# Gathering the four partial attention sums on the vector engine, and turning four heads at once

## What was changed

A block is no longer copied whole. VectorE copies quarter 0 of the bank (32 partitions) into partition quarter `h % 4` of a new SBUF tile `heads_t`, and then adds quarters 1, 2 and 3 to it, each add waiting for the one before. Transposition and division are done once for four heads, after every fourth head (`turned_with`). The bank of the other heads is free when the last add is done. The products with the zero tile `none`, which cleared the lower quarters for `qb` 0, are gone; the adds take only the written columns of that block instead. A turn may be set one step later than before.

```diff
 
 ST = 2
 BUFS = 3
+TOGETHER = P // 32
 RING = 3 * GT
 DIAG_AT = (0, GW, 2 * GW, 2 * GW - P)
 DIAG_W = 2 * GW + 2 * P
...
     return isinstance(STEPS[u][0], int)
 
 
+def turned_with(h):
+
+    return h % TOGETHER == TOGETHER - 1
+
+
 def block_of(m):
 
     return QB * (m // NP) + QB - 1 - PRODUCTS[m % NP][1]
...
         def product():
             m = ready.pop(0)[1]
             beside[u].append(("V", m))
-            if m % NP in ENDS:
-                turns[block_of(m)] = u + 1
+            if m % NP in ENDS and turned_with(m // NP):
+                turns[block_of(m)] = u + 2
 
         def turn(b):
             beside[u].append(("T", b))
...
         bounded = pool.sb("bounded", [1, 1], I32)
         sums = pool.sb("sums", [P, GT, D + 1])
         osb = [pool.sb(f"osb{u}", [P, GW]) for u in range(2)]
+        heads_t = pool.sb("heads_t", [P, QB, GW])
+        recips = pool.sb("recips", [P, GT, TOGETHER])
         mcol = pool.sb("mcol", [P, NT, QB])
         rowmax = pool.sb("rowmax", [P, NT])
         shift = pool.sb("shift", [P, 2, NT], F32R)
...
                 two = blocks[:, 7:9, :] if part else blocks[:, 0:5:GW // P, :]
                 v.tensor_tensor(two, two, tri.unsqueeze(1).to_broadcast([P, 2, P]), ALU.mult).then_inc(masked, 1)
 
-            def copy(m):
-                n = block_of(m)
+            def gather(m):
+
+                b = block_of(m)
+                h, n = divmod(b, QB)
                 dve.wait_ge(p_free, NP + m + 1)
-                v.tensor_copy(osb[n % 2][:, :], psO[n % 2][:, :]).then_inc(o_ok, 1)
-
-            def divide(h, n):
-
+                bank = psO[b % 2]
+                to = heads_t[32 * (h % TOGETHER):32 * (h % TOGETHER) + 32, n, :]
+                if n == QB - 1:
+                    v.tensor_copy(to, bank[0:32, :]).then_inc(added, 1)
+                    for c in range(1, GT):
+                        dve.wait_ge(added, ADDS * b + c)
+                        part = to[:, c * P:]
+                        v.tensor_tensor(part, part, bank[32 * c:32 * c + 32, c * P:], ALU.add).then_inc(o_ok if c == GT - 1 else added, 1)
+                else:
+                    v.tensor_copy(to, bank[0:32, :]).then_inc(added, 1)
+                    for c in range(1, GT):
+                        dve.wait_ge(added, ADDS * b + c)
+                        v.tensor_tensor(to, to, bank[32 * c:32 * c + 32, :], ALU.add).then_inc(o_ok if c == GT - 1 else added, 1)
+
+            def divide(b):
+
+                h, n = divmod(b, QB)
+                at = QB * (h // TOGETHER) + n
                 qb = QB - 1 - n
-                dve.wait_ge(turned, QB * h + n + 1)
-                parts = psO[n % 2][:, :].rearrange("p (t g d) -> p t d g", t=GT, d=32)[:, :, 0:D + 1, :]
-                v.reduce_sum(sums[:, :, :], parts, AX).then_inc(o_free, 1)
-                dve.wait_ge(o_free, 2 + QB * h + n + 1)
-                v.reciprocal(recip[:, :], sums[:, :, D]).then_inc(recip_ok, 1)
-                dve.wait_ge(recip_ok, QB * h + n + 1)
-                v.tensor_tensor(o[:, qb * GT:(qb + 1) * GT, bass.ds(h * D, D)], sums[:, :, 0:D],
-                                recip[:, :].unsqueeze(2).to_broadcast([P, GT, D]), ALU.mult).then_inc(summed, 1)
-                dve.wait_ge(summed, QB * h + n + 1)
-
-            dve.sem_inc(o_free, 2)
+                dve.wait_ge(turned, at + 1)
+                sums = psO[b % 2][:, :].rearrange("p (t g d) -> p t g d", t=GT, d=32)
+                v.reciprocal(recips[:, :, :], sums[:, :, :, D]).then_inc(recip_ok, 1)
+                dve.wait_ge(recip_ok, at + 1)
+                first = (h + 1 - TOGETHER) * D
+                v.tensor_tensor(o[:, qb * GT:(qb + 1) * GT, first:first + TOGETHER * D].rearrange("p t (g d) -> p t g d", d=D),
+                                sums[:, :, :, 0:D], recips[:, :, :].unsqueeze(3).to_broadcast([P, GT, TOGETHER, D]),
+                                ALU.mult).then_inc(o_free, 1)
+                dve.wait_ge(o_free, at + 1)
+
             for step in range(NB * H + 1):
                 if step < NB * H and is_diag(step % NB):
                     mask(*divmod(step, NB))
                 for kind, n in BESIDE.get(step, []):
                     if kind == "T":
-                        divide(*divmod(n, QB))
+                        divide(n)
                     elif n % NP in ENDS:
-                        copy(n)
+                        gather(n)
 
         def bounded_tensor(pe):
             t = nc.tensor
...
                 n = QB - 1 - qb
                 if m == 0:
                     pe.wait_ge(v_in, h + 1)
-                if m in STARTS:
-                    pe.wait_ge(o_free, QB * h + n + 1)
+                old = QB * h + n - 2
+                if m in STARTS and old >= 0:
+                    if turned_with(old // QB):
+                        pe.wait_ge(o_free, QB * (old // QB // TOGETHER) + old % QB + 1)
+                    else:
+                        pe.wait_ge(o_ok, old + 1)
                 if kg == qb:
                     pe.wait_ge(masked, 2 * QB * h + 2 * n + 2)
                     operands = [diag[n % 2][:, DIAG_AT[c]:DIAG_AT[c] + GW - P * c] for c in range(GT)]
...
                     pe.wait_ge(p_ok, NB * h + made + 1)
                     place = [(TILES * h + PLACE[(qb, GT * kg + c)]) % RING for c in range(GT)]
                     operands = [ring[:, f * GW:(f + 1) * GW] for f in place]
-                if qb == 0:
-                    for c in range(1, GT):
-                        t.matmul(psO[n % 2][32 * c:32 * c + 32, :], none[:, :], operands[0], start=True, stop=False, tile_position=(0, 32 * c))
                 for c, p in enumerate(operands):
                     ins = t.matmul(psO[n % 2][32 * c:32 * c + 32, GW - p.shape[1]:], vs[h % 2][:, GT * kg + c, :], p,
-                                   start=m in STARTS and (qb > 0 or c == 0), stop=m in ENDS, tile_position=(0, 32 * c))
+                                   start=m in STARTS, stop=m in ENDS, tile_position=(0, 32 * c))
                 ins.then_inc(p_free, 1)
 
-            def turn(h, n):
-                pe.wait_ge(o_ok, QB * h + n + 1)
+            def turn(b):
+                pe.wait_ge(o_ok, b + 1)
                 for m in range(GT):
-                    ins = t.transpose(psO[n % 2][:, m * P:(m + 1) * P], osb[n % 2][:, m * P:(m + 1) * P], k["ident"][:, :])
+                    ins = t.transpose(psO[b % 2][:, m * P:(m + 1) * P], heads_t[:, b % QB, m * P:(m + 1) * P], k["ident"][:, :])
                 ins.then_inc(turned, 1)
 
             pe.sem_inc(p_free, NP)
...
                     score(*divmod(step + BUFS - 1, NB))
                 for kind, n in BESIDE[step]:
                     if kind == "T":
-                        turn(*divmod(n, QB))
+                        turn(n)
                     else:
                         values(*divmod(n, NP))
 
```

More of the change, by code:

```diff
@@ L511, in attend @@
         pr = [ring[:, 2 * GW * r:2 * GW * (r + 1)].rearrange("p (a q) -> p a q", a=2) for r in range(PR)]
-        none = pool.sb("none", [P, 32])
         longest = pool.sb("longest", [P, 1])
@@ L538, in attend @@
             pool.sem(n) for n in ("row_ok", "rows_in", "ones_in", "early_in", "keys_in"))
-        diag_seen, probs_seen, turned, summed, o_free = (
-            pool.sem(n) for n in ("diag_seen", "probs_seen", "turned", "summed", "o_free"))
+        diag_seen, probs_seen, turned, added, o_free = (
+            pool.sem(n) for n in ("diag_seen", "probs_seen", "turned", "added", "o_free"))
         ROWS = len(HALVES) * len(Q_PARTS) * 16
@@ L548, in attend @@
         N_HEAD = sum(e[0] in "MTF" for e in PLAN)
-        CLEARED = 4
+        CLEARED = 3
+        ADDS = GT - 1
         ONES = len(HALVES) * NSTK * 16
@@ L943, in _ @@
                     nc.gpsimd.memset(vs[u][:, :, :], 0.0).then_inc(clear, 1)
-                nc.gpsimd.memset(none[:, :], 0.0).then_inc(clear, 1)
                 nc.gpsimd.memset(one_row[:, :], 1.0).then_inc(clear, 1)
```

## The computation

```python
qkv = jnp.einsum('bte,fe->btf', query, in_proj_weight).reshape(b, t, 3, H, D)
...
q = q / math.sqrt(D)
scores = jnp.einsum('bhqd,bhkd->bhqk', q, k)
...
scores = jnp.where(causal[None, None], scores, jnp.float32(-jnp.inf))
attn = jax.nn.softmax(scores, axis=-1)
out = jnp.einsum('bhqk,bhkd->bhqd', attn, v)
```

## Where the time went without the edit

| | before |
|---|---|
| median time | 2651.55 us |
| time of the profiled execution | 2654.72 us |
| its span | 2652.9 us |
| TensorE busy (PE) | 2370.1 us, 89% |
| ScalarE busy (ACT) | 1557.2 us, 59% |
| VectorE busy (DVE) | 1214.8 us, 46% |
| exponentials into the ring of probabilities, 128x1024 | 896 of 1037 ns, idle before them 80.5 us |
| exponentials into the diagonal tiles | 256 of 728 ns, idle before them 22.9 us |
| mean granted TensorE clock | 0.944 |

### Its profile

The page is one execution under the profiler, slowest core; times in us unless marked ns, Lnnn a source line. Parts: engine busy times, 40 slices in busy tenths (PEclk is TensorE's granted clock), DMA queues, the critical chain, the costliest instruction groups (busy, mean ns, idle before and its releaser), DMA issues. The chain is left out here.

```text
span 2652.9 us, 38356 instructions
## 1 busy us (share of the span) xinstructions
PE 2370.1 (89%) x15087; PEld 1347.2 (51%) x15087; DVE 1214.8 (46%) x2496; ACT 1557.2 (59%) x2199; POOL 627.0 (24%) x543
## 2 busy tenths in 40 slices
PE   8699999999999999998788659999499889839998
PEld 4333333333333333333777548888245555528997
DVE  5312222222222222223656636655477777565564
ACT  4389999999999999996432125544222222115554
POOL 0000000000000000000133445766244443433443
PEclk9889999999999999998899779999799989959999
DMA  5463333334333334302100125565300000032442
GB/s 197 151 79 48 49 49 48 49 48 49 48 49 49 48 49 48 49 1 93 69 25 24 56 65 144 133 154 117 80 17 17 17 25 24 33 115 70 111 123 37
DMA packets 107284, 176.18 MB, mean 66 GB/s; under 512 B 18776, under 2 KB 80728, under 8 KB 104024
## 3 DMA queue, kind: packets, MB, share of 16 engines
q1 hardware_dynamic: 87064, 145.61, 25.9%
q0 software_dynamic: 19968, 27.96, 6.0%
q10 hardware_dynamic: 64, 0.07, 0.0%
HBM read 123.96 MB, written 49.18 MB: 65 GB/s over the span
## 5 line engine op out<-in xcount | busy, mean ns | idle before, releaser
L592 ACT ACTIVATE att_ring<-att_scores 128x1024 f32<-128x1024 f32 x896 | 864.3, 1037 | 80.5 <-PE att_scores L655 58.9
L655 PE MATMUL att_scores<-att_qs,att_ks 49*128 49x512 f32 (+3 forms) x2304 | 482.0, 450 | 24.9 <-DMA att_ks<-att_one_row 16.5
L655 PEld LDWEIGHTS att_scores<-att_qs,att_ks 49*128 49x128 f32 x2304 | 209.3, 185 | 563.8 <-ACT att_ring L592 431.9
L680 PE MATMUL att_psO<-att_ring,att_vs 128*32 128x512 f32 x3584 | 478.7, 606 | 2.2
L604 DVE TENSOR_TENSOR att_diag<-att_diag,const_tri 128x256 f32<-128x256 f32 x256 | 104.7, 420 | 599.5 <-ACT att_diag L592 599.5
L735 POOL COPY att_vs<-values_vall 128x544 f32<-128x544 f32 x16 | 10.7, 668 | 971.5 <-PE att_psO L680 971.1
L592 ACT ACTIVATE att_diag<-att_scores 128x1024 f32<-128x1024 f32 (+1 forms) x256 | 171.0, 728 | 22.9 <-PE att_psO L680 16.1
L680 PE MATMUL att_psO<-att_diag,att_vs 128*32 128x384 f32 (+3 forms) x1024 | 144.4, 446 | 0.0
L2072 POOL TENSOR_TENSOR lin_spread<-lin_qsT,const_head 128x1024 f32<-128x1024 f32 x64 | 120.2, 1900 | 71.7 <-issue 36.5
L680 PEld LDWEIGHTS att_psO<-att_ring,att_vs 128*32 128x32 f32 x3584 | 71.2, 108 | 127.3 <-issue 95.4
L2384 PE MATMUL lin_psA<-lin_spread,lin_kexp 128*128 128x512 f32 x256 | 131.4, 640 | 4.4 <-POOL lin_spread L2072 1.2
(11 more groups left out here) (362 smaller groups left out, 3578.9 us busy)
## 6 DMA issues: line engine op xcount, KB each, us to landing
att_qs<-qparts_dram SPq DMA_DIRECT2D x90, 256.0 KB, 9.6
att_ks<-kparts_dram SPq DMA_DIRECT2D x90, 256.0 KB, 20.0
experts_w<-L_ffn_w SPq DMA_DIRECT2D x16, 1024.0 KB, 7.2
qparts_dram<-qkv_part SPq DMA_DIRECT2D x16, 512.0 KB, 4.3
kparts_dram<-qkv_part SPq DMA_DIRECT2D x16, 512.0 KB, 5.0
first_o<-L_ffn_Wg SPq DMA_DIRECT2D x16, 512.0 KB, 3.8
first_o<-L_ffn_Wu SPq DMA_DIRECT2D x16, 512.0 KB, 4.8
first_o<-L_ffn_Wd SPq DMA_DIRECT2D x16, 512.0 KB, 6.6
```

Source lines behind the costliest of these rows:

```text
L592: nc.scalar.activation(dst, flat(scores[step % BUFS])[:, 0:dst.shape[1]], ACT.Exp).then_inc(p_ok, 1)
L655: ins = t.matmul(flat(scores[(NB * h + u) % BUFS])[:, at:at + GW - q0], ks[h % NSTK][half:half + SROWS + 1, kt * P:(kt + 1) * P], qs[h % N ...
L680: ins = t.matmul(psO[n % 2][32 * c:32 * c + 32, GW - p.shape[1]:], vs[h % 2][:, GT * kg + c, :], p, start=m in STARTS and (qb > 0 or c == ...
```

## Forecast, written ahead of the run

In the attention, ScalarE's exponentials and TensorE's products run almost level, so block ends show as ScalarE waits. The sum was 2651.6 + 30 + 32 - 6, about 2708 us, with a range from 2672 to 2738 us.

## On the chip

New time over old: 1.0287, so slower.

The kernel takes 2728.1 us after the change (median of four runs, 2725.27 to 2731.02) against 2651.53 us before: a ratio of 1.0287, 95% interval 1.0269 to 1.0305. It is slower by 76.6 us; about 56 us were forecast, and the time lies in the forecast range. The profiled execution has a span of 2729.0 us.

What follows compares the result with a forecast made beforehand.

Steps and rivals of the forecast that it cites:

- Main cause: Attention, block ends: the gather on VectorE holds the second triangle, so the diagonal product starts at about 708.9 instead of 708.47, 0.4 us later.
- Price of a short operation: VectorE's gather: cost goes by columns, not partitions, 0.69 us per operation, so a gather takes 2.85 us instead of 0.69.
- fewer turns: TensorE, attention: 96 of 128 turns go; the other side has them off the path at about 0.6 us each, 2594 us.
- Heads without turns: Attention, 96 blocks without a turn: 0.4 us later each, two shortest blocks per head neutral, about 30 us.
- Turned heads: Attention, 32 blocks with a turn: the turn waits for the gather until 708.4 instead of 707.45, 1.0 us each, about 32 us.
- Zero products: TensorE, 16 first blocks: removal gives back some 6 us, estimated as a third of a 1.05 us product each.

## Afterwards

### Why the prediction was right, and where its sum was off

In this part the gather is the copy of quarter 0 and the three adds behind it; a turn is TensorE's transposition of a block, with the division behind it; a turned head is each fourth one, in which turns are left, and the others are plain. Lengths of heads are read from the times of GpSimd's copies of values, one at each head's end.

- **Main cause, right.** The prediction said that the gather of four dependent operations would hold the second triangle of the next block, in VectorE's order, and with it the diagonal product and the scores of TensorE and ScalarE behind them. The gather took 2.83 us from start to end, where 2.85 was forecast, and the diagonal product of a block without a turn started 3.2 to 3.3 us after it began, where 3.4 was forecast and 2.97 was the distance before. With the triangle moved ahead of the gather and nothing else changed, the kernel took 2636.6 us instead of 2728.1; the same move on the kernel before changed nothing (ratio 1.0001). With the three adds left out, and the sums incomplete, it took 2573.9 us. So the loss is the gather's length, at a place of VectorE's order where TensorE waits for what comes next. The Trainium skill, "TensorE: Matmul & The Clock Gate", section on the architectural detail of the array, calls VectorE's queue strict first in, first out; the trace agrees: the triangle's input was ready at 748.54 us, and it ran at 751.72, behind the adds.
- **Price of a short operation, right.** The prediction priced copies and adds on 32 partitions from two rows of 128 partitions, which could not show that the price is the same. It is: 681 and 685 ns, against 692 and 691 there.
- **Why fewer turns did not help.** Removing 96 of 128 turns is a true gain: with the triangle ahead of the gather a head without turns takes 63.05 us against 68.47 before. It was paid back at the end of every block, as a wait of TensorE for VectorE (90.0 us before the diagonal products alone).
- **Heads without turns, about right.** Forecast was 30 us for twelve heads, 2.5 us each; undisturbed ones grew from 68.47 to 70.3 to 70.7 us, 1.9 to 2.2 each.
- **Turned heads, mis-sized.** Forecast was 1.0 us for each of 32 blocks with a turn, 32 us, or 8 us per turned head. The wait of a turn for its gather was there (0.89 us; setting the long blocks' turns later, beside the triangle's move, took 24 us off). But two of the three turned heads that can be read grew by only 5.6 us (to 74.07 and 74.10; the third, which shows a lower clock at its start, by 8.3), and the head behind each by 7.5 to 8.4, of which about 2 is what any head grew: 11 to 12 us together. The failed term is the head's end, which the sum took as an ordinary block: there the division that frees the next head's bank waits behind a gather, TensorE idles 2.70 us, and it comes back at the lower clock (granted 0.57 in the 8 us behind). With that division ahead of the gather the kernel took 2715.0 us, 13 us less, and the heads behind the turned ones were 2.9 to 4.6 us shorter, 11.9 together.
- **Zero products, worth little.** The prediction counted their removal as a gain of 6 us, from a third of a product's time and not from a run. Put back, they made an undisturbed plain head longer by 0.2 us at most, and the kernel about 7 us faster (2720.8 against 2728.1 us; ratios 1.0247 and 1.0287). At a head's end TensorE waits for the bank of the next head anyway, 0.85 us in a plain head and 0.20 with the products put back. How the 7 us come about stays open.
- **The sum, in part luck.** The forecast was 20 us short of 2728.1. By the lengths of the heads, twelve plain growths are about 24 us (30 forecast), four turned heads about 22 (32 forecast), the ends of three turned heads about 18 (nothing forecast beyond the blocks' own 1.0 us), and the other 11 or so lie in heads that ran in part at a lower clock and behind the last head (nothing forecast). So two terms that were too large made up for part of what the sum left out; that the forecast came this near does not show that its terms were right.

### What to carry to other kernels

Work moved from a busy engine to one with idle time is free only if nothing that the busy engine waits for comes next in the other's order: look at what stands behind the insertion point, and how long before its use it was done. Here the triangle was done 1.95 us before the product that needs it, the gather was 2.1 us longer than the copy, and a turn of 0.66 us that had hidden part of the wait was gone. An add over 32 partitions cost VectorE as much as an operation over 128 (685 and 691 ns), so gathering partition quarters by adds multiplied the time, from 0.69 to 2.83 us. When a longer operation has to stay, issue the short operation that others wait for ahead of it; here, with the triangle first, that turned a loss of 2.9% into a gain of 0.7%, and with the turns of the five longest blocks set two steps later as well, of 1.6%.

### What was not expected of the hardware

Small idle stretches at a head's end were sometimes followed by TensorE's lower clock level. Two heads of the kernel after, a plain one at 284 us and a turned one at 943, begin alike behind a plain head: TensorE idles 0.85 us and soon after 1.2 us. The rows below give a stretch and its length, the busy time (and instructions) of TensorE, its weight loads, VectorE, ScalarE and GpSimd, and then the granted clock, the DMA engines' share and GB/s. The first head was disturbed (clock 0.79) and the other was not (1.00, last row); the row between is the end of a turned head (0.68):

```profile
284.00:300.00 16.00, 13.90 (x77) 3.72 (x77) 4.27 (x9) 11.71 (x14) 0.67 (x1) 0.79 1.02 129
431.00:447.00 16.00, 12.19 (x63) 3.67 (x56) 6.23 (x13) 7.53 (x10) 0.67 (x1) 0.68 0.98 122
...
943.00:958.00 15.00, 12.90 (x90) 3.74 (x86) 4.58 (x9) 13.35 (x16) 0.66 (x1) 1.00 0.98 123
```

The timeline of the first stretch after:

```profile
285.65 1.07 PE L704 MATMUL att_psO<-att_ring,att_vs 128*32 128x512 f32 x8 [0.85 <-POOL att_vs L759]
...
288.59 1.91 PE L704 MATMUL att_psO<-att_diag,att_vs 128*32 128x512 f32 x8 [1.20 <-DVE att_diag L612]
...
291.58 1.93 PE L704 MATMUL att_psO<-att_ring,att_vs 128*32 128x512 f32 x8
```

Products that take 1.06 us at the upper level (2.4 GHz) take 1.91 and 1.93 here, near the lower one (1.2 GHz), and the head took 73.41 us, 2.8 more than its equals. The turned head that begins at 650 us shows the same two idle times (0.84 and 1.22 us) and the lower clock (0.76 from 650 to 664 us); it is the one of 76.76 us. The wait of 0.85 us is put down to GpSimd, but the row of its copy ends at 284.93 us; the gather that frees the bank ends at 285.55 (283.43 + 2.12), just before the product. With the zero products back, the wait at the same place is 0.20 us and the stretch is undisturbed (granted clock 1.00 from 281 to 297 us):

```profile
282.68 1.07 PE L708 MATMUL att_psO<-att_ring,att_vs 128*32 128x512 f32 x8 [0.20 <-POOL att_vs L763]
...
285.61 1.04 PE L708 MATMUL att_psO<-att_diag,att_vs 128*32 128x512 f32 x8 [1.21 <-DVE att_diag L613]
```

That this is what the zero products gain is not shown. The kernel after with only the division moved ahead of the gather has no zero products either, and the same two heads begin there at the upper level:

```profile
282.01 1.06 PE L710 MATMUL att_psO<-att_ring,att_vs 128*32 128x512 f32 x8 [0.84 <-POOL att_vs L765]
...
284.95 1.04 PE L710 MATMUL att_psO<-att_diag,att_vs 128*32 128x512 f32 x8 [1.21 <-DVE att_diag L612]
```

They took 70.65 and 74.07 us in its profile. So the same idle times are followed by the lower level in one execution and not in another, and what decides it stays open.
